# A two-layer graph network on one core: earlier, interleaved scatters, a new order of the first loads, and split rows moved by 128 bytes

**Profiler page.** One profiled execution on the slowest core, in us unless ns is written; L12 is line 12 of the kernel. 1 busy time (PEld: TensorE's weight loads), 2 busy tenths in 40 slices (PEclk: granted clock), 3 DMA queues, 4 the chain that ended last, 5 costly groups with the idle time before them and its releaser, 6 DMA issues.

```text
span 2353.5 us, 50011 instructions
## 1 busy us (share of the span) xinstructions
PE 2273.5 (97%) x13524; PEld 1994.0 (85%) x13524; DVE 1932.1 (82%) x5816; ACT 1140.8 (48%) x2664; POOL 1276.3 (54%) x999
## 2 busy tenths in 40 slices
PE   4999989999999979999999999998999999999996
PEld 3888877888888858888888888888999999999996
DVE  4777777777777767777777777778999999999997
ACT  3333333333333332222222222227888888888886
POOL 3224555444444424444444444435888888888887
PEclk9999999999999989999999999999999999999998
DMA  9996777667633334444444445436877888788884
GB/s 342 409 403 198 214 195 205 213 215 247 190 86 73 87 73 87 86 87 87 88 89 89 89 89 143 89 83 205 282 278 279 284 281 278 278 277 281 283 284 142
DMA packets 187551, 452.42 MB, mean 192 GB/s; under 512 B 23850, under 2 KB 95306, under 8 KB 187462
## 3 DMA queue, kind: packets, MB, share of 16 engines
q1 hardware_dynamic: 134470, 396.21, 48.1%
q0 software_dynamic: 50272, 52.68, 14.9%
q10 hardware_dynamic: 2720, 2.62, 0.3%
HBM read 259.02 MB, written 192.42 MB: 192 GB/s over the span
## 4 chain that ended last, share of the span: by engine, by line
PE 32%; DVE 23%; issue 8%; POOL 1%; DVEq 0%; DMA 0%; ACT 0%; POOLq 0%; ACTq 0%
PE psM L623 29%; DVE cst L1149 6%; DVE dst_row L1127 5%; DVE psM L1118 5%; DVE dst_row L1134 2%; DVE psS L1160 2%; PE psT L573 1%; DVE loA L886 1%; DVE loB L886 1%; DVE cnr L1140 1%; PE psS L586 0%; PE psS L584 0%; PE psM L667 0%; DVE cnr L1143 0%; PE psM L692 0%
## 5 line engine op out<-in xcount | busy, mean ns | idle before, releaser
L989 DVE SCALAR_TENSOR_TENSOR xg<-psM,cw,xg 128x256 f32<-128x256 f32 x1568 | 684.5, 478 | 324.7 <-PE psM L623 324.3
L623 PE MATMUL psM<-basis_hi,hiA 128*128 128x512 f32 x1960 | 792.8, 404 | 26.0 <-DVE loA L886 26.0
L623 PE MATMUL psM<-basis_hi,loA 128*128 128x512 f32 x1960 | 775.9, 396 | 0.0
L623 PE MATMUL psM<-basis_lo,hiA 128*128 128x512 f32 x1960 | 773.9, 395 | 0.0
L493 POOL DMA_INDIRECT agg<-magg,sidx x156 | 247.4, 1586 | 635.2 <-ACT magg L770 403.6
L623 PEld LDWEIGHTS psM<-basis_hi,hiA 128*128 128x128 f32 x1960 | 370.4, 189 | 95.5 <-issue 31.5
L623 PEld LDWEIGHTS psM<-basis_hi,loA 128*128 128x128 f32 x1960 | 369.7, 189 | 86.3
L623 PEld LDWEIGHTS psM<-basis_lo,hiA 128*128 128x128 f32 x1960 | 371.7, 190 | 65.6
L739 ACT ACTIVATE xg<-psM,cw 128x256 f32<-128x256 f32 x392 | 164.9, 472 | 367.1 <-DVE xg L1099 221.7
L550 POOL TENSOR_TENSOR xg<-dst_row,xg 128x512 f32<-128x512 f32 x196 | 253.2, 1292 | 130.9 <-DVE dst_row L1134 130.8
L543 POOL TENSOR_TENSOR xg<-xg,b_bc 128x512 f32<-128x512 f32 x196 | 253.9, 1301 | 1.0 <-ACT dst_row L847 1.0
(11 more groups left out here) (100 smaller groups left out, 4260.2 us busy)
## 6 DMA issues: line engine op xcount, KB each, us to landing
xg<-in_x_dram SPq DMA_DIRECT2D x196, 512.0 KB, 5.5
agg<-agg_init SPq DMA_DIRECT2D x194, 512.0 KB
basis_raw<-agg SPq DMA_DIRECT2D x98, 512.0 KB, 6.5
dst_row<-agg SPq DMA_DIRECT2D x98, 512.0 KB, 4.1
out_dram<-xg SPq DMA_DIRECT2D x97, 512.0 KB, 4.8
pre_e<-xg SPq DMA_DIRECT2D x98, 128.0 KB, 3.9
xg<-pre_e SPq DMA_DIRECT2D x98, 128.0 KB, 3.3
dst_row<-in_dst_dram SPq DMA_DIRECT2D x10, 625.0 KB, 11.5
```

Source lines behind the costliest of these rows:

```text
L623: last = pe.matmul(psM[b][:], h[:, k % 2, kh * P:(kh + 1) * P], w[:, kh, b * W2:(b + 1) * W2], start=(n == 0), stop=(n == 3 * KH - 1))
L989: dve.scalar_tensor_tensor(out=acc[:, s, j], in0=psM[b][:, j * D:(j + 1) * D], scalar=cw[:, s, n + 2:n + 3], in1=acc[:, s, j], op0=ALU.mul ...
```

**Old kernel.**

| | before |
|---|---|
| time, median of 3 (lowest to highest) | 2358.14 us (2354.74 to 2358.42) |
| profiled execution: its time, its span | 2355.6 us, 2353.5 us |
| mean granted TensorE clock | 0.989 |
| TensorE (PE) busy | 2273.5 us, 97% |
| VectorE (DVE) busy | 1932.1 us, 82% |
| GpSimd (POOL) busy | 1276.3 us, 54% |
| chain that ended last | PE 32%, DVE 23%, issue 8% |

**Reference program.**

```python
def rgcn_layer(h, basis, comp, loop_w, bias, src, dst, etypes, enorm):
    hsrc = h[src]
    coef = comp[etypes]
    msg = 0
    for b in range(10):
        msg = msg + coef[:, b:b+1] * (hsrc @ basis[b])
    agg = segment_sum(msg * enorm, dst, num_segments=50000)
    return agg + bias + h @ loop_w

h0 = relu(layernorm(x))
h = relu(rgcn_layer(h0, basis1, ...))
h = relu(rgcn_layer(h, basis2, ...)) + h0
out = x + layernorm(h) * ln_g + ln_b
```

**Change tried.** The iota for `spare` and the first block of `x` rows move to the front of their queues; the bias load moves behind the ten loads of the destination rows, and the loads of `ln_g` and `ln_b` to tile 2. The scatters start at round 20 as before, but one a round, with a second, ahead of the gathers, in even rounds while they are behind. Up to 72 tiles (before: 48) use the 24 held slots, and the load of `basis2` moves from tile 60 to tile 80. The matrix of equal destinations and the scatter index of a tile are made one tile later. A filler tile grows from 32 to 160 bytes, so that all tiles behind it (`hiA`, `loA`, `hiB`, `loB`, `same` and the small ones) stand 128 bytes further.

```diff
+    HELD = 3 * (MR + TE)
-        sb("gap1", [P, 8])
+        sb("gap", [P, 40])
         hiA = sb("hiA", [P, 2, W2], F32R)
...
         def magg(l, t):
-            if l == 0 and t < 2 * (MR + TE):
+            if l == 0 and t < HELD:
...
             load_list(dst_i, dst, s_dst)
-            load_bias(0, bias1)
+            load_stat_x(0, 0)
             for part in range(ROW_PARTS):
                 load_dst_row(part)
-            for j in range(2):
-                sp.dma_start(g_bc[:, j, :], ...)
-                sp.dma_start(b_bc[:, j, :], ...)
-            for k in range(2):
-                load_stat_x(0, k)
+            load_bias(0, bias1)
+            load_stat_x(0, 1)
...
                 if t == 2:
+                    for j in range(2):
+                        sp.dma_start(g_bc[:, j, :], ...)
+                        sp.dma_start(b_bc[:, j, :], ...)
...
-                if t == 3 * MR:
+                if t == HELD + 2 * TE:
...
-                    sp.wait_ge(e[0]["scat"], 16 * 2 * (MR + TE))
+                    sp.wait_ge(e[0]["scat"], 16 * HELD)
...
+            pool.iota(spare[:], pattern=[[0, ET]], base=N, channel_multiplier=1, ...)
             pool.wait_ge(s_src, 16 * 3)
             for t in range(3):
                 gather_rows(0, t)
...
             for t in range(3):
                 gather_coefs(t)
-            pool.iota(spare[:], pattern=[[0, ET]], base=N, channel_multiplier=1, ...)
...
             for t in range(ET + 1):
+                if t >= LAG and t % 2 == 0 and done + 1 < t:
+                    scatter(0, done)
+                    done += 1
                 if t + 3 < ET:
                     gather_rows(0, t + 3)
                     gather_coefs(t + 3)
                 if t >= LAG:
-                    for _ in range(2):
-                        if done < t:
-                            scatter(0, done)
-                            done += 1
+                    scatter(0, done)
+                    done += 1
...
                     weigh(0, 0, 0, 0)
-                    dve.wait_ge(s_dst_row, 16 * ROW_PARTS)
...
+                        if before:
+                            if l == 0 and isinstance(t, int) and t == 1:
+                                dve.wait_ge(s_dst_row, 16 * ROW_PARTS)
+                            same_e(t - 1, 1 - s)
                         if here:
-                            same_e(t, s)
                             combine(t, s, 1)
...
-                        if here and l == 0:
-                            count_e(t, s)
+                        if before and l == 0:
+                            count_e(t - 1, 1 - s)
...
-                            detour_e(t)
+                            detour_e(t - 1)
...
-                            index_e(t)
+                            index_e(t - 1)
```

More of the change, by code:

```diff
@@ L50, in rgcn_kernel @@
     LAG = 20
+    HELD = 3 * (MR + TE)
     ROW_PARTS = 10
     assert KH == 2 and W2 == 512 and B == 2 * NBK and NBK == 5
-    assert NG % 2 == 0 and ET % 2 == 0 and HG * 2 == ET and MR % TE == 0 and ET > 3 * (MR + TE)
+    assert NG % 2 == 0 and ET % 2 == 0 and HG * 2 == ET and MR % TE == 0 and ET > HELD + 3 * TE
     assert (N - (NG - 1) * GR) % TG == 0 and E % ROW_PARTS == 0
@@ L147, in magg_free @@
         def magg_free(t):
-            return t - (MR + TE) if t < 2 * (MR + TE) else t - TE
+            return t - (MR + TE) if t < HELD else t - TE
         a1 = basis_raw[:, :, :].rearrange("p k n -> p (k n)")[:, 0:AS * TG * D].rearrange("p (s w) -> p s w", s=AS)
@@ L322, in _ @@
             load_list(dst_i, dst, s_dst)
-            load_bias(0, bias1)
+            load_stat_x(0, 0)
             for part in range(ROW_PARTS):
                 load_dst_row(part)
-            for j in range(2):
-                sp.dma_start(g_bc[:, j, :], flat(ln_g).to_broadcast([P, D])).then_inc(s_gb, 16)
-                sp.dma_start(b_bc[:, j, :], flat(ln_b).to_broadcast([P, D])).then_inc(s_gb, 16)
-            for k in range(2):
-                load_stat_x(0, k)
+            load_bias(0, bias1)
+            load_stat_x(0, 1)
             done1 = 0
@@ L341, in _ @@
                 if t == 2:
+                    for j in range(2):
+                        sp.dma_start(g_bc[:, j, :], flat(ln_g).to_broadcast([P, D])).then_inc(s_gb, 16)
+                        sp.dma_start(b_bc[:, j, :], flat(ln_b).to_broadcast([P, D])).then_inc(s_gb, 16)
                     sp.wait_ge(s_loop_lo, 1)
@@ L496, in scatter @@
                                         ).then_inc(el["scat"], 16)
+            pool.iota(spare[:], pattern=[[0, ET]], base=N, channel_multiplier=1,
+                      allow_small_or_imprecise_dtypes=True).then_inc(s_fill, 1)
             pool.wait_ge(s_src, 16 * 3)
@@ L506, in _ @@
                 gather_coefs(t)
-            pool.iota(spare[:], pattern=[[0, ET]], base=N, channel_multiplier=1,
-                      allow_small_or_imprecise_dtypes=True).then_inc(s_fill, 1)
             pool.wait_ge(s_fill, 1)
```

**Effect.** The kernel now needs 1.1% less time.

| | before | after |
|---|---|---|
| time, median of 4 runs each, in us (lowest to highest) | 2357.72 (2354.74 to 2358.42) | 2330.98 (2330.53 to 2332.23) |
| ratio to before (95% interval) | | 0.989 (0.9873 to 0.9907) |
| profiled execution: its time, its span | 2355.6, 2353.5 | 2330.96, 2328.9 |
| mean granted TensorE clock | 0.989 | 0.988 |
| TensorE (PE) busy | 2273.5 | 2259.1 |

The account below looks back on a forecast made before the run. TensorE was taken to bound the first edge layer, working without a break except in two places. Savings of 7.3 + 1.5 + 9.7 + 1 - 2, about 18 us, gave 2340 us, between 2318 and 2352.

Parts of the forecast that it names:

- I leave the shift of the split rows at nothing.: Split rows standing 128 bytes further: forecast no effect; if it cost TensorE 1.2%, 27 us, the time would be about 2367 us.
- The start, 7.3 + 1.5 us: First edge layer's start: iota first ends TensorE's wait for tile 1's split, saving 7.3 us, plus 1.5 of slow matmuls.
- The first scatter may hold gather 23, perhaps 2 us.: At the first scatter: the aggregate's initial rows land when memory lets them, so gather 23 may be held; perhaps 2 us lost.
- Catching up, 9.7 + 1 us: Scatters' catching up, first edge layer: gathers between scatters save TensorE's 9.7 us wait and most of about 1 us lower clock.
- All of it reaches the end.: Whole kernel: all of the about 18 us saved reaches the end, since later stages follow TensorE's chain.

**Why the gain came, and where the prediction was off.**

The measured 26.7 us have two causes of about the same size. One is the place of the split rows, the high and low parts of the gathered rows that TensorE multiplies: a filler tile that is 128 bytes larger, put alone into the kernel before, made each tile of edges shorter and the kernel 11.9 us faster. The other is the new order of loads, scatters and small work, which brought 13.5 us without the larger filler.

The whole was forecast as 18 us (2340, with a range of 2318 to 2352), and 2330.98 was measured. The way was right and most of the terms were not. That the time still lies within the range is in part luck, as the misses went both ways. The lead of the changed kernel, which is how much earlier it gets to a tile than the kernel before, was 8.2 us at tile 20. It fell by 9.8 to tile 22, rose by 16.9 to tile 40 and by 11.2 more to the last tile of layer 2; this last rise is mostly the shift's, which was forecast as nothing.

- **"I leave the shift of the split rows at nothing."** This step failed. The filler of 128 bytes more, put alone into the kernel before, took the time from 2356.47 to 2344.62 us (ratio 0.9949, interval 0.9932 to 0.9965), and the changed kernel without it took 2342.96. A tile of 30 products of 512 columns and a few small ones shortens from 8.134 to 8.067 us in layer 1 and from 7.418 to 7.331 in layer 2, with the same instructions, no waits of TensorE and a granted clock of 1.00. Between 1000 and 1100 us the products with the basis start on average 235 ns apart before and 232 after, and 30 times this difference is about what a tile of layer 2 gains. These products read the split rows, which moved, and the basis, which stands ahead of the filler and did not. At these rates the gain would be 15.1 us over both layers; about 12 came through, as stalls elsewhere took up the rest. The rival, that the new order of the work shortens the tiles, fell: without the shift the periods were 8.140 and 7.418. With the basis and all behind it moved by 128 bytes too, the short periods stayed, so the address of the split rows modulo 256 bytes does not decide. That their distance to a tile ahead of them does fits the runs, but is not shown. The Trainium skill, page "SBUF — State Buffer", section "Who interferes with whom", says that TensorE reads moving operand and weights through two independent ports and waits for no other engine. From that rule alone one would expect the place of a tile to be indifferent; here it is worth 0.8% and 1.2% of a tile's time, and the measurement decides. Which tiles must stand how, and what in the chip does it, is open.
- **The start, 7.3 + 1.5 us.** The mechanism was right: with the iota first the coefficients came at 23.55 instead of 34.05, and TensorE's wait of 7.3 us for the split of tile 1 was gone. The gain at tile 2 was larger, 11.3 us: TensorE's first product with the basis also came 3.1 us earlier (20.27, before 23.37), because GpSimd's maximum over all edges, for which VectorE waits, now ran at 16.29 and not at 20.69. But 5.7 of the 11.3 were lost at tile 4, which the prediction lacked: the third block of x rows was issued behind 15 fills of the aggregate and the moved loads, and VectorE waited 5.6 us for it. At tile 20 the lead was 8.2 us, near the 8.8 forecast only because these two misses cancelled in part. With these x rows issued first, the lead at tile 4 was 10.7 us.
- **"The first scatter may hold gather 23, perhaps 2 us."** GpSimd issues in order, so a scatter that waits until the aggregate is filled keeps back the gather of tile 23 behind it. The step was named and its size was wrong. It cost 9.7 us: 8.0 us of idle TensorE and the slower products behind it. With the extra scatter beginning two rounds later, the two tiles concerned took 16.0 us instead of 26.0, and the kernel 2320.39 us instead of 2330.98. The prediction allowed the aggregate's fill to be late but put too little on how late. The runs fit that memory, and not TensorE, sets when the first scatter can go: it went at 195.4 us before, at 199.9 in the changed kernel, at 198.0 with the extra scatter later and at 197.5 with the x rows first, while VectorE's last addition for tile 20 came at 206.0 before and at 194 to 198 in the other three. In these four kernels the DMA engines are busy all the time from 50 to 195 us (shares of 0.98 to 1.03).
- **Catching up, 9.7 + 1 us.** Gathers between the scatters were to end TensorE's waits while the held sums are scattered. The mechanism was right, the size too small: the lead grew by 16.9 us from tile 22 to 40, of which 1.2 are the shift (18 tiles at 0.067 us). TensorE idles 10.6 us between 222 and 400 us in the kernel before and not at all in the changed one. The granted clock was 0.91 on average in the 20 us from 340 us before, by estimate 1.8 us lost; in the changed kernel it is 1.00 throughout. The remaining 3 us are not settled. Part of them may be that idle time is counted from the end of a product: products of 0.39 us start 0.23 us apart, so each of the 10 stalls would hide some 0.16 us more.
- **"All of it reaches the end."** Nearly: of 26.5 us at the last tile of layer 2, 24.6 were left in the span. But what is won early in layer 1 is not safe by itself. With the wait at tile 4 taken away the kernel still took 2330.37 us, since the gain was given back at tiles 20 to 56: at first by the wait for the filled aggregate, then by GpSimd's scatters, of which three in two tiles took it 16.6 us and TensorE 16.1.

That the node stage became 1.9 us longer was not tried further. With the larger filler alone it was 0.1 us longer, so it came with the new order; the cause is open.

**What to carry to other kernels.**

Compare two traces by the time of one instruction that runs once a tile: stalls show as steps, and a changed rate of the bound engine as a slope that no list of waits contains. Move a wait for memory in an in-order queue behind the work that others need from that queue; a scatter that waits for its target holds every gather behind it. And where operands of the bound engine are laid out by chance, try another place for them; here 128 bytes were worth about 12 us, more than the 9.7 us of the stall at the first scatter.

**What the runs showed of the hardware that was not expected.**

- The place of the split rows changes TensorE's rate: moved by 128 bytes, with all tiles behind them, they shortened a tile by 0.8% in layer 1 and by 1.2% in layer 2; 64 bytes did so in layer 1 (8.069 us) and hardly in layer 2 (7.411).
- GpSimd idled 8.2 us ahead of the iota, which the profile puts down to issue. Moved to the front, the iota ran at 2.82 us without such a wait. But idle time of the same kind, 7.2 us, now stands ahead of GpSimd's first addition of the node stage, as the waits from 1500 to 1700 us in the kernel after show:

```profile
POOL xg L545 <- issue: 7.2, 1, 7.2
```

- Three scatters with nothing but gathers between them landed slower. With the x rows issued first, GpSimd waited 5.6 to 6.3 us for the scatter before in every second tile from 232 to 482 us; in the kernel before, 2.5 to 4.6 us were usual.
